# One exponential for both heads in the second application of a graph attention kernel, issued behind the first tanh of the next recomputed step

## The chip, the cores and the metric

The kernel runs on one NeuronCore of a Trainium2 chip. The metric is the device time of one execution in microseconds, taken as the median of several runs. Before the change three runs gave 2485.97 us as the median, from 2481.36 to 2486.21.

## The reference

`x` is 4096 x 256 and `adj` a 4096 x 4096 pattern of zeros and ones with ones on the diagonal. A graph attention layer with four heads of 64 columns is followed by three hops of a graph convolution. What matters here is the attention, which is formed once and applied twice:

```python
Xw  = einsum('hnd,hde->hne', Xh, W)
sig = sigmoid(f1[:, :, None] + f2[:, None, :])      # f1 of the row, f2 of the column
att = masked_softmax(adj * sig, adj != 0)            # both masks are adj here
Xa  = einsum('hij,hjd->hid', att, Xw)                # first application
emb = mlp_block(batchnorm(Xa))
Y   = einsum('hij,hjd->hid', att, emb)               # second application
out = mlp_block(elu(Y @ W.T))
x   = layernorm(x + out)
x   = layernorm(x + x @ w0 + adj @ x @ w1 + adj @ adj @ x @ w2 + adj @ adj @ adj @ x @ w3)
```

The unnormalised weight of a pair of nodes is exp(sigmoid(f1 + f2)) where `adj` is one, and zero elsewhere. With sigmoid(z) = 0.5 + 0.5 tanh(z / 2), and since a constant factor drops out of a softmax, the kernel forms it as tanh, then exp with a scale of 0.5, then a multiplication with the mask. The division by the sums of the weights is done afterwards.

## The kernel before, in words

The attention is cut into 4 **blocks** (two halves of 2048 rows, times two pairs of heads). In a block the 4096 columns are gone through in 32 **steps** of 128 columns: 8 iterations `j` of 4 steps `t` = 0 to 3. A step's weights are a tile `ring[:, t]` of 128 columns by two heads by 2048 rows, so `ring` has four slots, one for each `t`, and a slot is used again one iteration later. A step takes this way:

- ScalarE (ACT) writes tanh of one head into the slot (line 682), then that of the other head, then the exponential in place (line 668 for both heads at once, 128 x 4096, or line 691 for one head, 128 x 2048).
- VectorE (DVE) multiplies the slot with the mask, one instruction for each head (line 875), and copies the 128 x 128 left operand of the matmul into `lhs[:, t]` (line 881).
- TensorE (PE) contracts the slot into the sums in PSUM (line 466, eight matmuls of 512 columns, which the trace shows as 16 records; in the first application another eight for the denominators, line 472). After the last one the semaphore `contracted[t]` goes up.

In the **first application** (`a == 0`) all 128 steps are made this way. The exponential of a step stands behind the first tanh of the step after it (lines 685 to 687). The masked weights of the odd steps (t = 1, 3) are also written to DRAM by SyncE (SP). In the **second application** (`a == 1`) the odd steps are read back from DRAM (2 MB each, line 375), and only the even ones (t = 0, 2) are recomputed: 64 steps, two in each of 32 iterations. TensorE takes them in the order 0, 1, 2, 3.

The order on each engine is written out by hand; between the engines there are counting semaphores:

- ACT may write the first tanh of a step into slot t when TensorE is done with the step that was there an iteration before (line 676, `contracted[t]`).
- An exponential waits until both tanhs of its own step have written (`tanh_done`).
- The masks wait for the exponential (`exp_done`) and for the mask's load (`mask_in`). In the second application each head has its own exponential before the change and the mask of a head waits for that one alone (line 874).
- TensorE waits for both masks of the step, or for the load from DRAM on odd steps, and for `lhs_ready`.
- SP issues the load of an odd slot when TensorE has released it (line 374), and the next byte mask of an even step when the masks before it are done (line 381), all in one queue.

At the beginning of each block but the first, ACT also makes an exponential of a finished block's sums (`elu_exps`, line 761) and issues the loads of `f1_rows` for the block after (line 657); DVE scales the sums (line 1064). The whole second application ends when TensorE has contracted step 3 of the last iteration.

Of the kernel before, what the change touches and what calls it, by code (L numbers as in the profile page):

```python
# [19 lines left out]
ACT = mybir.ActivationFunctionType  # L20
# [16 lines left out]
STEPS = 4  # L37
ITERS = NT // STEPS
APP = BLOCKS * ITERS
# [13 lines left out]
def gnn_kernel(nc, x, xT, adjT, head_w, head_wT, v1, v2_row, params, enc_wT, dec_wT, hop_w, out):  # L53
# [53 lines left out]
    ring = att("ring", [P, STEPS, 2, SPAN])  # L107
# [41 lines left out]
    with ctx:  # L149
# [6 lines left out]
        def slots(name, n=2):  # L156
            return [sem(f"{name}{i}") for i in range(n)]
# [24 lines left out]
        tanh_done = slots("tanh_done", STEPS)  # L182
        exp_done = slots("exp_done", STEPS)
# [450 lines left out]
        def _(act):  # L634
# [18 lines left out]
            def load_f1(b):  # L653

                half, q = b // PAIRS, b % PAIRS
                for hh in range(2):
                    act.dma_start(f1_rows[:, q, hh], f1_dram[2 * q + hh, half * SPAN:(half + 1) * SPAN]
                                  .partition_broadcast(P)).then_inc(f1_in[hh], 16)
# [5 lines left out]
            def exps(use, t):  # L664

                both = ring[:, t].rearrange("p h i -> p (h i)")
                act.wait_ge(tanh_done[t], 2 * use + 2)
                act.activation(both, both, ACT.Exp, scale=0.5).then_inc(exp_done[t], 1)  # L668

            def scores(a, b, j, t):  # L670


                q, it = b % PAIRS, b * ITERS + j
                use = a * APP + it

                act.wait_ge(contracted[t], use + START)
                if t % 2:
                    act.wait_ge(spilled[t], 16 * it + START)
                for hh in range(2):
                    if isinstance(j, int):  # L680
                        act.wait_ge(f1_in[hh], 16 * (a * BLOCKS + b + 1))
                    act.activation(ring[:, t, hh], f1_rows[:, q, hh], ACT.Tanh,  # L682
                                   bias=f2_half[:, ds(j * STEPS + t, 1), 2 * q + hh], scale=0.5
                                   ).then_inc(tanh_done[t], 1)
                    if a == 0 and hh == 0 and (b or t or not isinstance(j, int) or j):

                        exps(use if t else use - 1, (t - 1) % STEPS)
                if a == 1:
                    for hh in range(2):
                        act.wait_ge(tanh_done[t], 2 * use + hh + 1)  # L690
                        act.activation(ring[:, t, hh], ring[:, t, hh], ACT.Exp, scale=0.5).then_inc(exp_done[t], 1)  # L691

            def mlp(tag, bias):


                s = chunk[tag]

                def prepare(ch, c):
                    if tag == "enc":
                        for q in range(PAIRS):  # L700
                            here = hT[:, q, ds(ch * CHUNK, CHUNK)]
                            ins = act.activation(here, here, ACT.Identity, bias=norm[:, 3, q:q + 1],
                                                 scale=norm[:, 2, q:q + 1])
                        ins.then_inc(s["cin"][c], 1)

                def chunk_elu(i, c):
                    act.wait_ge(s["mm"][c], i + 1 + START)
                    act.wait_ge(s["h"][c], i + START)
                    for o in range(PAIRS):
                        src = chunk_ps[c][:, o * BANK:(o + 1) * BANK]  # L710
                        act.activation(cexp[:, c, o], src, ACT.Exp, bias=par[:, bias, o:o + 1])
                        ins = act.activation(crelu[:, c, o], src, ACT.Relu, bias=par[:, bias, o:o + 1])
                    ins.then_inc(s["act"][c], 1)

                prepare(0, 0)
                prepare(1, 1)
                with act.Fori(0, CHUNKS // 2 - 1) as i:
                    for c in range(2):
                        prepare(2 * i + 2 + c, c)
                        chunk_elu(i, c)  # L720
                for c in range(2):
                    chunk_elu(CHUNKS // 2 - 1, c)
# [3 lines left out]
            for b in range(BLOCKS):  # L726
                for t in range(STEPS):
                    scores(0, b, 0, t)
                    if t == 1:
                        if b == 0:  # L730

                            for c in range(2):
                                act.wait_ge(set_mm[c], CHUNKS // 2 + START)
                                act.wait_ge(f1_stored[c], 16 * CHUNKS // 2 + START)

                        load_f1((b + 1) % BLOCKS)
                with act.Fori(1, ITERS) as j:
                    if b == 0:

                        act.wait_ge(f2_ready, j + 1)  # L740
                    for t in range(STEPS):
                        scores(0, b, j, t)
# [2 lines left out]


            for t in (0, 2):
                scores(1, 0, 0, t)
            act.wait_ge(weights_in, SETUP_LOADS + 3 * 16)
            act.wait_ge(coefficients_ready, 1)  # L750
            mlp("enc", PARAMS.index("enc_mlp_b"))
# [5 lines left out]
            def elu_exps(b):  # L757

                half, q = b // PAIRS, b % PAIRS
                act.wait_ge(evacuated, BLOCKS + b + 1)  # L760
                act.activation(inv_blk[:], hT[:, q, half * SPAN:(half + 1) * SPAN], ACT.Exp).then_inc(elu_exp, 1)

            for b in range(BLOCKS):
                if b:
                    for t in (0, 2):
                        scores(1, b, 0, t)
                    elu_exps(b - 1)
                if b + 1 < BLOCKS:
                    load_f1(b + 1)
                with act.Fori(1, ITERS) as j:  # L770
                    for t in (0, 2):
                        scores(1, b, j, t)
            elu_exps(BLOCKS - 1)
            mlp("dec", PARAMS.index("dec_mlp_b"))

# [37 lines left out]
        def _(dve):  # L813
# [22 lines left out]
            for h in range(H):  # L836
                a = slice(D * (h % 2), D * (h % 2 + 1))
# [29 lines left out]
            def mask_scores(a, use, t, m):  # L867

                for hh in range(2):

                    if a == 0:
                        dve.wait_ge(exp_done[t], use + 1)
                    else:
                        dve.wait_ge(exp_done[t], APP + 2 * (use - APP) + hh + 1)
                    dve.tensor_tensor(ring[:, t, hh], ring[:, t, hh], m, ALU.mult).then_inc(masked[t], 1)  # L875

            def keep_lhs(use, t, j, q):
# [111 lines left out]
            def first(b, j, t, last=False):  # L989
                half, q = b // PAIRS, b % PAIRS  # L990
                use = b * ITERS + j
                keep_lhs(use, t, j, q)
                if q == 0:

                    if t < STEPS - 1:
                        take_bytes(b, j, t + 1)
                    elif not last:
                        take_bytes(b, j + 1, 0)
                    dve.wait_ge(adj8_ready[t], half * ITERS + j + 1)
                else:  # L1000
                    dve.wait_ge(mask_in[t], 16 * (half * ITERS + j + 1))
                mask_scores(0, use, t, mask8[:, t % 2])
# [14 lines left out]
            b = BLOCKS - 1  # L1017
# [21 lines left out]
            for k in range(2):  # L1039
                with dve.Fori(k * CHUNKS // 4, (k + 1) * CHUNKS // 4) as i:  # L1040
                    for c in range(2):
                        dve.wait_ge(chunk["emb"]["mm"][c], i + START)
                        apply_bn(cin[:, c], 2 * i + c, chunk["emb"]["cin"][c])

                dve.wait_ge(mask_in[2 * k], 16 * (HALVES * ITERS + 1))
                mask_scores(1, APP, 2 * k, mask8[:, k])
# [5 lines left out]
            def second(b, j, t):  # L1052
                use = APP + b * ITERS + j
                keep_lhs(use, t, j, b % PAIRS)
                if t % 2 == 0 and (b or not isinstance(j, int) or j):
                    dve.wait_ge(mask_in[t], 16 * (HALVES * ITERS + b * ITERS + j + 1))
                    mask_scores(1, use, t, mask8[:, t // 2])
# [93 lines left out]
            for n in range(HOPS):  # L1151
                last = n == HOPS - 1
                dst = (q1, q0)[n % 2]
                with dve.Fori(0, BLOCKS) as ib:
                    for c in range(2):
                        b = n * 2 * BLOCKS + 2 * ib + c
# [118 lines left out]
```

## Time and profile before

| | |
|---|---|
| Median of three runs | 2485.97 us (2481.36 to 2486.21) |
| Profiled execution | span 2481.6 us from first to last instruction; the page gives no other time of it |
| Busy: PE, ACT, DVE | 2130.9 us (86%), 1899.8 us (77%), 1348.0 us (54%) |
| Exponentials of the second application (line 691) | 128 instructions, 236.4 us |
| Exponentials of the first application (line 668) | 128 instructions, 461.4 us |
| Tanhs of both (line 682) | 384 instructions, 746.6 us |
| Masks of both (line 875) | 384 instructions, 862.6 us |
| Second application, from its first matmul to its last | 1088.12 to 1578.92 us |

Times in a view of the trace are microseconds from the start of the span. In a timeline a row is one instruction or a run of equal ones (x2, x64), with the time from the start of the first to the end of the last; in square brackets stands how long the engine was idle before, and what released it. Two successive ScalarE instructions overlap a little, so the step from start to start is shorter than the duration of one. "PEclk" is the granted clock of TensorE as a share of 2.4 GHz: 1.00 is 2.4 GHz, 0.50 is 1.2 GHz.

### The profile page before, as it was taken

What the parts mean: (1) busy time and instruction counts of PE and PEld (TensorE: products, weight loads), DVE (VectorE), ACT (ScalarE), POOL (GpSimd) and SP (SyncE); (2) the same over time, 40 slices, a digit from 0 to 9 for tenths busy, and PEclk for the clock granted to TensorE, in tenths of its full rate; (3) what the DMA queues carried; (4) which work ended last, traced back from release to release, by engine and by line L of the source; (5) the groups of instructions that cost most, each with busy time, mean ns of one, the idle gap of its engine ahead of it and who ended that gap; (6) DMA issues with size and microseconds to landing.
All of it is one profiled execution on the core that took longest, in us unless ns stands there. A gap on an engine that the chain in (4) does not pass through costs nothing.

```text
span 2481.6 us, 28828 instructions
## 1 busy us (share of the span) xinstructions
PE 2130.9 (86%) x10052; PEld 1084.6 (44%) x10052; DVE 1348.0 (54%) x1273; ACT 1899.8 (77%) x1014; POOL 31.9 (1%) x41
## 2 busy tenths in 40 slices
PE   5777787778778777779898999869999999999997
PEld 3222222222222222243333333334688888888886
DVE  5878786679878766666666676754011111112222
ACT  4899999999999999659999999623455555555553
POOL 0000000000000000000000000011000000000000
PEclk8999999999999999889999999989999999999999
DMA  4999844479995444348888888322333333333332
GB/s 160 354 325 322 299 196 173 169 284 338 326 342 208 178 195 190 127 150 314 334 322 326 327 322 313 155 85 102 119 90 90 91 89 91 95 89 97 106 106 88
DMA packets 184073, 501.62 MB, mean 202 GB/s; under 512 B 11456, under 2 KB 126272, under 8 KB 156256
## 3 DMA queue, kind: packets, MB, share of 16 engines
q1 hardware_dynamic: 178368, 467.49, 52.8%
q10 hardware_dynamic: 2336, 16.81, 1.9%
q0 software_dynamic: 3328, 16.78, 1.7%
q8 instruction: 26, 0.43, 0.1%
q14 instruction: 15, 0.12, 0.0%
HBM read 329.00 MB, written 172.03 MB: 202 GB/s over the span
## 4 chain that ended last, share of the span: by engine, by line
issue 37%; PE 22%; ACT 17%; DVE 14%; DMA 8%; POOL 1%; DVEq 0%; SPq 0%; ACTq 0%; POOLq 0%
PE psA L466 9%; DVE ring L875 9%; ACT ring L668 7%; ACT ring L682 5%; PE psB L578 4%; PE psB L472 4%; ACT ring L691 3%; DMA mask<-adj_scratch 3%; DMA adj_scratch<-mask 2%; PE psB L466 2%; DMA out_dram<-total 1%; PE psA L435 1%; DMA cin<-in_xT 1%; DMA scores_scratch<-ring 1%; DVE hT L916 1%
## 5 line engine op out<-in xcount | busy, mean ns | idle before, releaser
L875 DVE TENSOR_TENSOR ring<-ring,mask 128x2048 f32<-128x2048 f32 x384 | 862.6, 2288 | 369.4 <-ACT ring L668 204.4
L466 PE MATMUL psA<-ring,lhs 128*64 128x512 f32 x3072 | 708.8, 607 | 239.9 <-DVE ring L875 221.1
L682 ACT ACTIVATE ring<-f_rows,f_half 128x2048 f32<-128x2048 f32 x384 | 746.6, 1990 | 43.5 <-PE psA L466 11.3
L808 ACT ACTIVATE adjr<-adj 128x2048 fp32r<-128x2048 uint8 x192 | 368.0, 1918 | 327.4 <-PE psA L607 161.3
L466 PEld LDWEIGHTS psA<-ring,lhs 128*64 128x64 f32 x3072 | 236.9, 139 | 712.5 <-issue 620.3
L668 ACT ACTIVATE ring<-ring 128x4096 f32<-128x4096 f32 x128 | 461.4, 3604 | 0.0
L607 PE MATMUL psA<-q,adjr 128*128 128x512 f32 (+1 forms) x1536 | 351.8, 390 | 3.4 <-DVE q L1139 3.4
L607 PE MATMUL psB<-q,adjr 128*128 128x512 f32 (+1 forms) x1536 | 350.1, 389 | 0.0
L607 PEld LDWEIGHTS psA<-q,adjr 128*128 128x128 f32 x1536 | 289.3, 188 | 64.6 <-ACT adjr L808 4.3
L607 PEld LDWEIGHTS psB<-q,adjr 128*128 128x128 f32 x1536 | 288.3, 188 | 59.9
L472 PE MATMUL psB<-ring,ones 128*32 128x512 f32 x2048 | 246.2, 598 | 0.0
L466 PE MATMUL psB<-ring,lhs 128*64 128x512 f32 x1024 | 228.0, 598 | 18.5 <-DVE ring L875 17.3
L691 ACT ACTIVATE ring<-ring 128x2048 f32<-128x2048 f32 x128 | 236.4, 1894 | 0.0
L1163 DVE TENSOR_TENSOR xw<-psA,xw 128x1024 f32<-128x1024 f32 x12 | 14.7, 1225 | 286.9 <-PE psA L607 286.9
L1163 DVE TENSOR_TENSOR xw<-psB,xw 128x1024 f32<-128x1024 f32 x12 | 14.7, 1225 | 275.7 <-PE psB L607 275.7
L466 PEld LDWEIGHTS psB<-ring,lhs 128*64 128x64 f32 x1024 | 79.6, 138 | 166.9 <-issue 147.5
L472 PEld LDWEIGHTS psB<-ring,ones 128*32 128x32 f32 x2048 | 53.4, 109 | 180.7 <-issue 180.7
L578 PE MATMUL psB<-hopw,x2T 128*128 128x512 f32 x256 | 113.0, 594 | 4.8 <-ACT product L791 3.6
L790 ACT ACTIVATE products<-psB 128x768 f32<-128x768 f32 x32 | 25.9, 810 | 83.0 <-PE psB L578 83.0
L987 DVE CAST mask<-mask 128x2048 uint8<-128x2048 f32 x64 | 78.3, 1223 | 13.5 <-DMA adj_scratch<-mask 8.4
L578 PEld LDWEIGHTS psB<-hopw,x2T 128*128 128x128 f32 x256 | 47.3, 190 | 60.6 <-issue 56.6
L881 DVE COPY lhs<-values 128x128 f32 (+1 forms) x256 | 50.9, 219 | 4.0 <-PE psA L466 3.8
(90 smaller groups left out, 739.6 us busy)
## 6 DMA issues: line engine op xcount, KB each, us to landing
scores_scratch<-ring SPq DMA_DIRECT2D x64, 2048.0 KB, 7.5
ring<-scores_scratch SPq DMA_DIRECT2D x64, 2048.0 KB, 8.4
mask<-in_adjT SPq DMA_DIRECT2D x64, 1024.0 KB, 8.7
adj<-adj_scratch SPq DMA_DIRECT2D x192, 256.0 KB, 2.6
mask<-adj_scratch SPq DMA_DIRECT2D x128, 256.0 KB, 6.5
f_rows<-f_scratch ACTq DMA_DIRECT2D x16, 1024.0 KB, 8.1
adj_scratch<-mask SPq DMA_DIRECT2D x64, 256.0 KB, 8.5
xw_scratch<-products POOLq DMA_DIRECT2D x8, 1536.0 KB, 5.9
```

Source lines behind the costliest of these rows:

```text
L466: mm = pe.matmul(acc[D * hh:D * hh + D, at], lhs[:, t, hh * D:(hh + 1) * D], ring[:, t, hh, at], start=first, stop=last, tile_position=(0, ...
L472: mm = pe.matmul(den[g:g + 32, k // 2 * BANK:(k // 2 + 1) * BANK], ones[:], ring[:, t, hh, k * BANK:(k + 1) * BANK], start=first, stop=las ...
L578: mm = pe.matmul(psB[:, (2 * (t % 2) + half) * BANK:(2 * (t % 2) + half + 1) * BANK], x2T[:, c, q, t * P:(t + 1) * P], hopw[:, q, half * B ...
L607: mm = pe.matmul(acc[:, m * BANK:(m + 1) * BANK], adjr[:, s, t, m * P:(m + 1) * P], src[:, ds(j, 1)].rearrange("p a k f -> p (a k f)"), st ...
L668: act.activation(both, both, ACT.Exp, scale=0.5).then_inc(exp_done[t], 1)
L682: act.activation(ring[:, t, hh], f1_rows[:, q, hh], ACT.Tanh, bias=f2_half[:, ds(j * STEPS + t, 1), 2 * q + hh], scale=0.5).then_inc(tanh_ ...
L691: act.activation(ring[:, t, hh], ring[:, t, hh], ACT.Exp, scale=0.5).then_inc(exp_done[t], 1)
L808: act.activation(adjr[:, s].rearrange("p t x -> p (t x)"), adj8[:, s], ACT.Copy).then_inc(cast_done[s], 1)
L875: dve.tensor_tensor(ring[:, t, hh], ring[:, t, hh], m, ALU.mult).then_inc(masked[t], 1)
L881: dve.tensor_copy(lhs[:, t:t + 1], values[:, ds(j * STEPS + t, 1), q * P:(q + 1) * P]).then_inc(lhs_ready[t], 1)
L987: dve.tensor_copy(mask8[:, t % 2], mask[:, t % 2]).then_inc(adj8_ready[t], 1)
L1163: dve.tensor_tensor(xw[:, c], acc[:, :, 1], xw[:, c], ALU.add).then_inc(sum1, 1)
```

## The change

In the second application the two exponentials of a recomputed step, 128 x 2048 each, become one instruction of 128 x 4096 (`exps`, as in the first application). It no longer follows the two tanhs of its own step. It stands between the first and the second tanh of the next recomputed step. The first two steps of the application, and the first of the next iteration, have no exponential behind their first tanh (`behind=False`), and the two exponentials that are left over are issued by themselves. Both masks now wait for the one exponential.

```diff
-            def scores(a, b, j, t):
+            def scores(a, b, j, t, behind=True):
...
-                if a == 1:
-                    for hh in range(2):
-                        act.wait_ge(tanh_done[t], 2 * use + hh + 1)
-                        act.activation(ring[:, t, hh], ring[:, t, hh], ACT.Exp, scale=0.5).then_inc(exp_done[t], 1)
+                    if a == 1 and hh == 0 and (t or behind):
+
+                        exps(use if t else use - 1, (t - 2) % STEPS)
...
             for t in (0, 2):
-                scores(1, 0, 0, t)
+                scores(1, 0, 0, t, behind=False)
+            exps(APP, 2)
...
-                with act.Fori(1, ITERS) as j:
+                if b == 0:
+                    for t in (0, 2):
+                        scores(1, b, 1, t, behind=False)
+                with act.Fori(1 if b else 2, ITERS) as j:
                     for t in (0, 2):
                         scores(1, b, j, t)
+            exps(2 * APP - 1, 2)
...
-                    if a == 0:
-                        dve.wait_ge(exp_done[t], use + 1)
-                    else:
-                        dve.wait_ge(exp_done[t], APP + 2 * (use - APP) + hh + 1)
+                    dve.wait_ge(exp_done[t], use + 1)
```

The rows below are ScalarE's instructions in program order, with the waits on semaphores that stand on them. The number behind a semaphore is t. A row without tiles belongs to the sequencer (it carries a wait or an address).

ScalarE, the loop over the iterations of a block in the second application, before; behind these rows follow the two exponentials of t = 2:

```order
L682 ISA [waits contracted0]
L682 ACTIVATE ring<-f_rows,f_half 128x2048
L682 ISA
L682 ACTIVATE ring<-f_rows,f_half 128x2048
L690 ISA
L691 ACTIVATE ring<-ring 128x2048 [waits tanh_done0]
L690 REGISTER_ALU
L691 ACTIVATE ring<-ring 128x2048 [waits tanh_done0]
L682 ISA [waits contracted2]
L682 ACTIVATE ring<-f_rows,f_half 128x2048
L682 ISA
L682 ACTIVATE ring<-f_rows,f_half 128x2048
```

The same loop in the change; here the whole body is shown:

```order
L682 ISA [waits contracted0]
L682 ACTIVATE ring<-f_rows,f_half 128x2048
L667 ISA
L668 ACTIVATE ring<-ring 128x4096 [waits tanh_done2]
L682 ISA
L682 ACTIVATE ring<-f_rows,f_half 128x2048
L682 ISA [waits contracted2]
L682 ACTIVATE ring<-f_rows,f_half 128x2048
L667 ISA
L668 ACTIVATE ring<-ring 128x4096 [waits tanh_done0]
L682 ISA
L682 ACTIVATE ring<-f_rows,f_half 128x2048
```

The exponential of t = 2 has moved behind the wait for `contracted0` and a tanh of the next iteration, and that of t = 0 behind the wait for `contracted2` and a tanh of t = 2.

ScalarE at the end of the last block, in the change, from the last rows of that loop on:

```order
L682 ISA [waits contracted2]
L682 ACTIVATE ring<-f_rows,f_half 128x2048
L667 ISA
L668 ACTIVATE ring<-ring 128x4096 [waits tanh_done0]
L682 ISA
L682 ACTIVATE ring<-f_rows,f_half 128x2048
L773 REGISTER_ALU
L773 COMPARE_AND_BRANCH
L668 ACTIVATE ring<-ring 128x4096 [waits tanh_done2]
L761 ACTIVATE inv_blk<-hT 128x2048 [waits evacuated]
```

The last exponential has no tanh of a later step ahead of it. On the other engines and on the DMA queues the order of the instructions stays as it was.

## Rows read from the trace of the kernel before

**Rows 1.** Windows: busy time of PE, PEld, DVE, ACT, POOL (count); clock; DMA.

```profile
1240.00:1300.00 60.00, 57.58 (x262) 19.61 (x260) 39.04 (x34) 60.00 (x33) 0.00 (x0) 1.00 0.89 327
```

**Rows 2.** Timeline of the second application, 1501 to 1524.

```profile
1501.25 3.88 ACT L682 ACTIVATE ring<-f_rows,f_half 128x2048 f32<-128x2048 f32 x2
...
1511.67 14.31 PE L466 MATMUL psB<-ring,lhs 128*64 128x512 f32 x64 [0.46 <-DVE ring L875]
...
1512.42 3.69 ACT L691 ACTIVATE ring<-ring 128x2048 f32<-128x2048 f32 x2
...
1514.35 4.49 DVE L875 TENSOR_TENSOR ring<-ring,mask 128x2048 f32<-128x2048 f32 x2 [2.55 <-ACT ring L691]
...
1516.02 3.88 ACT L682 ACTIVATE ring<-f_rows,f_half 128x2048 f32<-128x2048 f32 x2
...
1523.41 3.88 ACT L682 ACTIVATE ring<-f_rows,f_half 128x2048 f32<-128x2048 f32 x2
```

**Rows 3.** Timeline of the start of the second application, 1088 to 1100.

```profile
1088.12 21.18 PE L466 MATMUL psA<-ring,lhs 128*64 128x512 f32 x96 [2.19 <-DVE lhs L881]
...
1091.94 3.90 ACT L682 ACTIVATE ring<-f_rows,f_half 128x2048 f32<-128x2048 f32 x2 [4.84 <-PE psA L466]
...
1099.34 3.88 ACT L682 ACTIVATE ring<-f_rows,f_half 128x2048 f32<-128x2048 f32 x2
```

**Rows 4.** Timeline of the first application, 700 to 708.

```profile
700.30 3.88 ACT L682 ACTIVATE ring<-f_rows,f_half 128x2048 f32<-128x2048 f32 x2
700.50 4.49 DVE L875 TENSOR_TENSOR ring<-ring,mask 128x2048 f32<-128x2048 f32 x2 [1.53 <-ACT ring L668]
...
704.09 3.60 ACT L668 ACTIVATE ring<-ring 128x4096 f32<-128x4096 f32 x1
...
705.14 3.65 PE L466 MATMUL psA<-ring,lhs 128*64 128x512 f32 x16 [1.79 <-DVE ring L875]
...
707.59 3.88 ACT L682 ACTIVATE ring<-f_rows,f_half 128x2048 f32<-128x2048 f32 x2
707.79 4.49 DVE L875 TENSOR_TENSOR ring<-ring,mask 128x2048 f32<-128x2048 f32 x2 [1.52 <-ACT ring L668]
```

**Rows 5.** PE timelines: first matmuls behind long pauses, both applications.

```profile
302.27 5.16 PE L466 MATMUL psA<-ring,lhs 128*64 128x512 f32 x16 [5.03 <-DVE inv_den L934]
...
535.65 6.22 PE L466 MATMUL psA<-ring,lhs 128*64 128x512 f32 x16 [5.02 <-DVE inv_den L934]
...
774.02 6.50 PE L466 MATMUL psA<-ring,lhs 128*64 128x512 f32 x16 [5.03 <-DVE inv_den L934]
...
1226.58 8.94 PE L466 MATMUL psB<-ring,lhs 128*64 128x512 f32 x32 [5.55 <-DVE ring L875]
...
1242.55 7.09 PE L466 MATMUL psB<-ring,lhs 128*64 128x512 f32 x32 [0.16 <-DVE ring L875]
...
1351.96 9.39 PE L466 MATMUL psA<-ring,lhs 128*64 128x512 f32 x32 [5.34 <-DVE ring L875]
```

**Rows 6.** Windows of PE alone: length, busy (count), clock, DMA share, GB/s.

```profile
690.00:720.00 30.00, 22.31 (x130) 1.00 0.90 316
...
1223.50:1224.00 0.50, 0.00 (x0) 0.53 0.58 242
...
1230.00:1230.50 0.50, 0.50 (x4) 0.64 0.77 260
```

**Rows 7.** Waits in the second application: total us, times, longest.

```profile
DVE ring L875 <- DMA mask<-adj_scratch: 24.2, 8, 4.5
```

**Rows 8.** The page's DMA issues.

```profile
ring<-scores_scratch SPq DMA_DIRECT2D x64, 2048.0 KB, 8.4
...
mask<-adj_scratch SPq DMA_DIRECT2D x128, 256.0 KB, 6.5
```

**Rows 9.** Timeline: the last matmuls of the second application.

```profile
1564.97 13.95 PE L466 MATMUL psB<-ring,lhs 128*64 128x512 f32 x64 [1.89 <-DVE ring L875]
```

## The prediction

> **What bounds the kernel now.** I read the page for the place of the second application, then its windows, then its timeline. In 60 us of its steady part ScalarE is busy for 60.00 us and TensorE for 57.58, with the DMA engines at 0.89 [rows 1]. So ScalarE sets the pace, with TensorE a few per cent behind. In the timeline the first tanh of a step starts at 1501.25, 1516.02 and 1523.41 [rows 2]: an iteration of two recomputed steps takes 14.77 us, a step 7.385. TensorE needs 14.31 of them for its four steps, 3.58 each [rows 2].
>
> The reader is to see how much room there is behind an exponential. The step whose first exponential starts at 1512.42 is masked from 1514.35 to 1518.84 [rows 2]. TensorE takes about 3.82 us from its start on a step to the tanh that waits for it: at the start of the application it begins at 1088.12, and the tanh that waits for the first step runs at 1091.94 [rows 3]. So that slot is free at about 1518.84 + 0.15 + 3.82 = 1522.8, and its next tanh starts at 1523.41 [rows 2]. The loop from exponential through masks and matmuls back to the tanh of the same slot is closed with only some 0.6 us to spare.
>
> **The change, part by part.**
>
> *The exponentials.* Two of 128 x 2048 take 1516.02 - 1512.42 = 3.60 us from start to the next tanh [rows 2]. One of 128 x 4096 takes 707.59 - 704.09 = 3.50 [rows 4]. With its tanhs a step is 7.29 us in the first application (707.59 - 700.30 [rows 4]) against 7.385. This is a gain of 0.10 us a step on ScalarE, at most 6 us over 64 steps, if ScalarE stays the bound.
>
> *Where the exponential stands.* ScalarE now runs: tanh of slot 0, exponential of slot 2, second tanh of slot 0, tanh of slot 2, exponential of slot 0, second tanh of slot 2, and again. The tanh of slot 0 needs slot 0 contracted, and that needs the exponential of slot 0, of which only one second tanh lies between. The exponential of slot 2, which depends on none of this, is queued behind that waiting tanh. There are only two slots to recompute into, so there is no other work for ScalarE.
>
> The cycle from one first tanh to the next first tanh, worked out:
> - tanh to exponential: half of 704.09 - 700.30, 1.90 us [rows 4]
> - exponential's start to the first mask's start: 707.79 - 704.09 = 3.70 [rows 4]
> - the first mask's start to the matmuls' start: 705.14 - 700.50 = 4.64 [rows 4]
> - matmuls' start to the waiting tanh: 3.82 [rows 3]
>
> That is 14.06 us for each recomputed step where it was 7.385. Counted from the exponential's start the tanh can go after 3.70 + 4.64 + 3.82 = 12.16 us, and ScalarE has 3.50 + 1.90 = 5.40 us of work for them: it stands still for 6.8 us in every step.
>
> *TensorE's clock.* TensorE now works on two steps and then pauses for 14.06 - 7.09 = 7.0 us. Five pauses of 5.0 to 5.6 us stand in the trace, and behind each the matmuls are slower: a step of 3.65 us [rows 4] took 5.16, 6.22 and 6.50, and two steps of 7.09 took 8.94 and 9.39 [rows 5], so 1.51, 2.57, 2.85, 1.85 and 2.30 more. The granted clock went from 1.00 to 0.50 in the pause, about 1223.7, and back at about 1230.2, 3.6 us behind the restart at 1226.58 [rows 5, 6]. Pauses of 1.8 us as at 705.14 leave it at 1.00 [rows 4, 6]. The new pause is longer than the five, so I take a fall in every cycle, at about the mean of the five (2.22), 2.3 us. All of it lies in the step that the tanh waits for, since a step at 1.2 GHz takes longer than any of those slow stretches. The cycle is 16.36 us. The bounds for this term are 1.5 and 2.85 from the rows, below them nothing (the clock stays up), above them 3.65 (the whole step at half speed).
>
> The Trainium skill (TensorE: Matmul & The Clock Gate, "What's actually happening") says the opposite of the size: the ramp penalty is under 1% of a typical kernel's span and not worth a model. By it this term would be an estimated 25 us at most, and the sum about 2900. The rows above speak against it here, as the pause comes back in every cycle.
>
> *The cover.* Loads of odd slots are issued when TensorE has released the slot, land 8.4 us later [rows 8] and are needed a whole iteration later, now 33 us: hidden. SP's queue has the byte masks behind the same waits, 6.5 us [rows 8] with more than 10 to spare. DVE's waits for them, 24.2 us in 8 times [rows 7], mostly at block ends, go, but the cycle swallows that; they are in the old time that I compare with. `elu_exps` and the two load issues of a block's start fall into the new stand of ScalarE, and DVE's scaling and ELU between two masks likewise: nothing. If the cycle were short again, each would cost its 2 to 4 us three times. The three exponentials around the encoder, before the application, are followed by a wait for the encoder: nothing.
>
> *The sum.* The start is as before: TensorE's first four steps are ready at 1088.12, and the tanhs and exponential that follow are not bound by the new order. The tanh of slot 2 in the second iteration waits for the third step, 1088.12 + 3.82 + 2 x 3.58 = 1099.1 (before, 1099.34 [rows 3]). From it to the same tanh in the last of 32 iterations there are 60 cycles: 60 x 16.36 = 981.6, so 2080.7. Then exponential, masks and the start of the last four steps: + 1.90 + 3.70 + 4.64 = 2090.9. The four steps take 13.95 [rows 9] + 2.3: 2107.2. The exponential of slot 2 that is left over is masked in time for them. Before, this point was 1564.97 + 13.95 = 1578.92 [rows 9]. The change costs **528 us**. The profiled span is 2481.6; the median of the runs is 2485.97, 4.4 above. Against the median: **3014 us**, 21% slower.
>
> **The rivals.**
>
> *A: the clock stays up.* The same stall without the term of 2.3: 61 x 2.3 = 140 less, 2874. For it: in the first application TensorE pauses in every step at full clock. Against it: those pauses are 1.8 us, and every one of 5 us cost something.
>
> *B: the other side.* If ScalarE remains the bound, the step goes to 7.29 us and the kernel gains 6 us: 2480. For it: ScalarE is the saturated engine, and this order does run without a stop in the first application. Against it: there a slot comes back after four recomputed steps, 29 us, here after two. The point that decides is whether 12.16 us fit into what ScalarE has to do in that time, 5.40; they are short by 6.8. The Trainium skill (Perfetto Trace Analysis, "Optimizing Scalar/DVE Operations") has the rule for this side: group into larger operations where the engine is saturated, for some 93 ns each on ScalarE; 64 of them would be an estimated 6 us, which agrees with 0.10 us a step in rows 2 and 4.
>
> *C: the clock does not come back within the step.* A loss of 3.65 in each cycle instead of 2.3: 61 x 1.35 = 82 more, 3096. For it: the cycle is periodic, and the slow stretch may fall the same way each time. Against it: the longest of the five is 2.85.
>
> That the merged instruction or the order does not come about is excluded by the program order of ScalarE; what may be off is a hidden term in the cycle, of 0.15 us or so, 9 us in all.
>
> **How the numbers follow.** The forecast with a loss between 1.5 and 2.85 gives 3014 - 61 x 0.8 = 2965 to 3014 + 61 x 0.55 = 3048, and 9 us more on each side for the cycle: 2956 to 3057. It has 0.82. A has 0.06, C 0.06, B 0.02, and 0.04 is for a cost that I do not see. The range reaches over the forecast's bounds part of the way to A and C: 2945 to 3080. Of a change smaller than 0.2%, some 5 us, a measurement of this kernel tells nothing. B lies at that limit, so I split its 0.02 and some of the unseen: faster 0.02, same 0.01, slower 0.97.
>
> **What would show it.** Right: in the changed profile the waits of line 682 for TensorE's line 466 rise from a few to about 60, of some 7 to 10 us each; the merged exponentials take 3.6 us; first tanhs are 16 us apart; the two steps of TensorE take about 9.4 us with pauses of 7; the granted clock in the second application is around 0.7 to 0.85; DMA falls to half. ScalarE's busy time falls by some 6 to 12 us while the span grows. The first application and all behind the second keep their lengths. Wrong: a cycle of 14 us with the clock at 1.00 (A), of 17.7 (C), or ScalarE still busy all the time in the second application (B).

## The result, and the profile after

The changed kernel takes 3020.12 us (median of four runs, 3019.81 to 3020.74), against 2485.61 for the kernel before on the same chip: a ratio of 1.216, 95% interval 1.214 to 1.217. The forecast was 3014, with a range of 2945 to 3080.

The profiled execution has a span of 3018.1 us, 536.5 more than before. From its first to its last matmul the second application took 490.8 us and now takes 2112.96 - 1085.73 = 1027.2, which is 536.4 more. So the whole loss lies there. From the page of the changed kernel, busy times, the granted clock in 40 slices, and the groups that answer to the kernel before:

```profile
PE 2280.0 (76%) x10052; PEld 1113.3 (37%) x10052; DVE 1347.8 (45%) x1273; ACT 1900.6 (63%) x950; POOL 32.0 (1%) x41
```

```profile
PEclk8999999999999987777777777777899999999999
...
L876 DVE TENSOR_TENSOR ring<-ring,mask 128x2048 f32<-128x2048 f32 x384 | 862.6, 2288 | 905.1 <-ACT ring L668 904.8
...
L682 ACT ACTIVATE ring<-f_rows,f_half 128x2048 f32<-128x2048 f32 x384 | 752.8, 1990 | 560.3 <-PE psA L466 274.7
L668 ACT ACTIVATE ring<-ring 128x4096 f32<-128x4096 f32 x192 | 691.4, 3601 | 0.1
```

ScalarE has 64 fewer instructions and the same busy time as before. It now stands idle for TensorE ahead of its tanhs, and VectorE for the exponential ahead of its masks. Two cycles of the second application in the timeline:

```profile
1502.42 9.71 PE L466 MATMUL psB<-ring,lhs 128*64 128x512 f32 x32 [6.88 <-DVE ring L876]
...
1508.87 2.00 ACT L682 ACTIVATE ring<-f_rows,f_half 128x2048 f32<-128x2048 f32 x1 [9.21 <-PE psB L466]
1510.77 3.60 ACT L668 ACTIVATE ring<-ring 128x4096 f32<-128x4096 f32 x1
...
1514.28 1.99 ACT L682 ACTIVATE ring<-f_rows,f_half 128x2048 f32<-128x2048 f32 x1
1514.48 4.49 DVE L876 TENSOR_TENSOR ring<-ring,mask 128x2048 f32<-128x2048 f32 x2 [11.84 <-ACT ring L668]
...
1519.12 9.89 PE L466 MATMUL psB<-ring,lhs 128*64 128x512 f32 x32 [6.99 <-DVE ring L876]
...
1525.74 2.00 ACT L682 ACTIVATE ring<-f_rows,f_half 128x2048 f32<-128x2048 f32 x1 [9.47 <-PE psB L466]
```

These rows are to be read as one loop: tanh at 1508.87, exponential 1.90 later, first mask 3.71 later, matmuls 4.64 later, next first tanh 6.62 later. On this loop each engine waits for the one before it; the second tanh and the second step's matmuls run beside it. Where the kernel before had TensorE busy for 14.31 of 14.77 us [rows 2], it now pauses 7 us in each cycle, and ScalarE stands 9 us. The waits of the whole application, and its mean row in the windows (busy times in the order of rows 1):

```profile
DVE ring L876 <- ACT ring L668: 699.4, 62, 12.3
...
ACT ring L682 <- PE psA L466: 274.7, 32, 9.6
ACT ring L682 <- PE psB L466: 258.3, 30, 9.7
```

```profile
1090.00:2108.00 1018.00, 595.35 (x2008) 184.23 (x2006) 312.55 (x256) 464.12 (x189) 0.00 (x0) 0.74 0.42 152
```

62 waits of a tanh for TensorE, 533 us together, take up what the kernel lost. No wait of VectorE for a mask's load is left (24.2 us before [rows 7]). The granted clock is 0.74. Where it falls and comes back shows in half-microsecond windows (length, PE busy, clock, DMA share, GB/s); a clock between 1.00 and 0.50 means that it changed inside the window:

```profile
1500.50:1501.00 0.50, 0.00 (x0) 0.91 0.99 426
...
1507.50:1508.00 0.50, 0.50 (x4) 0.76 0.00 0
...
1514.50:1515.00 0.50, 0.00 (x0) 0.57 1.05 360
```

The two steps before 1502.42 ended at 1495.54, those from 1502.42 at 1512.13. The clock is still at 1.00 then, falls 5.4 us into the first pause and 2.4 us into the second, and stays at 0.50 for 5.3 us from the restart at 1502.42. All of that lies in the first of the two steps, the one that the tanh at 1508.87 waits for.

### The profile page after: what moved, and what is told of

The parts are those of the page before. It is cut to its first block, busy times and chain, and to the rows that moved or that the text cites. A ratio compares the mean times of both kernels' runs of the same rounds, so it can differ in the third digit from the quotient of the medians.

```text
span 3018.1 us, 28729 instructions
## 1 busy us (share of the span) xinstructions
PE 2280.0 (76%) x10052; PEld 1113.3 (37%) x10052; DVE 1347.8 (45%) x1273; ACT 1900.6 (63%) x950; POOL 32.0 (1%) x41
## 4 chain that ended last, share of the span: by engine, by line
issue 36%; PE 27%; ACT 16%; DVE 15%; DMA 5%; DVEq 1%; ACTq 1%; POOL 0%; SPq 0%; POOLq 0%
ACT ring L668 14%; PE psA L466 12%; DVE ring L876 11%; PE psB L466 7%; PE psB L578 3%; PE psB L472 3%; DMA adj_scratch<-mask 2%; DMA scores_scratch<-ring 1%; ACT ring L682 1%; DMA out_dram<-total 1%; PE psA L435 1%; DMA cin<-in_xT 1%; DVE hT L917 0%; DVE cexp L914 0%; PE psB L451 0%
## 5 line engine op out<-in xcount | busy, mean ns | idle before, releaser
L466 PE MATMUL psA<-ring,lhs 128*64 128x512 f32 x3072 | 782.1, 659 | 431.8 <-DVE ring L876 414.3
L682 ACT ACTIVATE ring<-f_rows,f_half 128x2048 f32<-128x2048 f32 x384 | 752.8, 1990 | 560.3 <-PE psA L466 274.7
L668 ACT ACTIVATE ring<-ring 128x4096 f32<-128x4096 f32 x192 | 691.4, 3601 | 0.1
L466 PEld LDWEIGHTS psA<-ring,lhs 128*64 128x64 f32 x3072 | 251.5, 151 | 962.8 <-issue 795.2
L466 PE MATMUL psB<-ring,lhs 128*64 128x512 f32 x1024 | 302.4, 757 | 215.0 <-DVE ring L876 215.0
L466 PEld LDWEIGHTS psB<-ring,lhs 128*64 128x64 f32 x1024 | 93.9, 174 | 423.5 <-issue 330.3
L523 PE MATMUL psA<-hT,encw 128*128 x64 | 31.5, 648 | 8.3 <-ACT hT L701 8.3
```

The source lines that it names most:

```text
L466: mm = pe.matmul(acc[D * hh:D * hh + D, at], lhs[:, t, hh * D:(hh + 1) * D], ring[:, t, hh, at], start=first, stop=last, tile_position=(0, ...
L523: mm = pe.matmul(chunk_ps[c][:, o * BANK:(o + 1) * BANK], w[:, q, o * P:(o + 1) * P], hT[:, q, ds((2 * i + c) * CHUNK, CHUNK)], start=q == ...
```

## The experiments

The edits of the first four runs are against the changed kernel or the kernel before, as each says. The kernel before stood at 2484.85 us beside the first four and at 2483.41 beside the last three.

| Run | Median us | Ratio to before, 95% interval |
|---|---|---|
| merge_only | 2516.11 | 1.0129 (1.0113 to 1.0146) |
| order_only | 2847.56 | 1.1459 (1.1440 to 1.1478) |
| warm | 2889.65 | 1.1629 (1.1610 to 1.1649) |
| three_slots | 2492.46 | 1.0038 (1.0027 to 1.0048) |
| three_elu | 2475.53 | 0.9966 (0.9954 to 0.9979) |
| before_masks | 2472.14 | 0.9953 (0.9940 to 0.9966) |
| three_elu_masks | 2464.90 | 0.9922 (0.9909 to 0.9935) |

### merge_only: the merged exponential in its old place

```diff
                 if a == 1:
-                    for hh in range(2):
-                        act.wait_ge(tanh_done[t], 2 * use + hh + 1)
-                        act.activation(ring[:, t, hh], ring[:, t, hh], ACT.Exp, scale=0.5).then_inc(exp_done[t], 1)
+                    exps(use, t)
...
-                    if a == 0:
-                        dve.wait_ge(exp_done[t], use + 1)
-                    else:
-                        dve.wait_ge(exp_done[t], APP + 2 * (use - APP) + hh + 1)
+                    dve.wait_ge(exp_done[t], use + 1)
```

> The kernel before with the two exponentials of a recomputed step merged, but left where they stood, behind both tanhs of their own step. Theory (the place of the exponential, behind a tanh that waits for the slot, closes the loop): the masks of head 0 start 1.8 us later, so the loop over one slot takes 1.90 + 2.03 + 12.16 = 16.1 us an iteration where ScalarE alone would need 14.9 and the kernel before took 14.77; the clock stays at 1.00. At most 31 x 1.3 = 41 us slower than before, less what the waits at block ends already cost: 2505 to 2527 us. Rival (the merged instruction, because both masks wait for it, is what costs): most of the 535 us, 2900 us or more. Rival (fewer instructions help by themselves): 2480 us.

2516 us, 31 over the kernel before. TensorE's timeline of an iteration, two steps a row:

```profile
1402.59 7.09 PE L466 MATMUL psA<-ring,lhs 128*64 128x512 f32 x32 [1.39 <-DVE ring L870]
1410.20 7.09 PE L466 MATMUL psA<-ring,lhs 128*64 128x512 f32 x32 [0.53 <-DVE ring L870]
1418.60 7.09 PE L466 MATMUL psA<-ring,lhs 128*64 128x512 f32 x32 [1.31 <-DVE ring L870]
```

From 1402.59 to 1418.60 an iteration takes 16.0 us, as worked out (16.1), at full clock. So the merge alone is a loss too, and a small one: VectorE gets its first head later, and the 0.6 us that the loop had to spare [rows 2, 3] are not enough. It is 6% of what the change cost. ScalarE's waits for TensorE ahead of a first tanh, 16.7 us in the second application of the kernel before, are 40.5 us here:

```profile
ACT ring L682 <- PE psA L466: 21.7, 22, 4.8
ACT ring L682 <- PE psB L466: 18.8, 18, 5.4
```

### order_only: two exponentials in the new place

```diff
+            def exp_each(use, t):
+
+                for hh in range(2):
+                    act.wait_ge(tanh_done[t], 2 * use + hh + 1)
+                    act.activation(ring[:, t, hh], ring[:, t, hh], ACT.Exp, scale=0.5).then_inc(exp_done[t], 1)
...
-                        exps(use if t else use - 1, (t - 2) % STEPS)
+                        exp_each(use if t else use - 1, (t - 2) % STEPS)
...
-                    dve.wait_ge(exp_done[t], use + 1)
+                    if a == 0:
+                        dve.wait_ge(exp_done[t], use + 1)
+                    else:
+                        dve.wait_ge(exp_done[t], APP + 2 * (use - APP) + hh + 1)
```

The two exponentials that are left over are also issued by `exp_each`.

> The changed kernel with the exponential cut into one for each head again, in the new place behind the next recomputed step's first tanh, and the mask of a head waiting for its own exponential as before. Theory: the cycle is 1.90 + 1.93 + 4.64 + 3.82 = 12.3 us and, as TensorE pauses 5.2 us in it, 1.5 to 2.9 us more for the clock: 14.6 us a step, 2860 to 2950 us, most likely 2906. Rival (the merged instruction is what costs): 2486 us, as before.

2847.6 us: the order by itself costs 363 us, some two thirds of the change, and with the merge 535. That is below the range of the expectation. TensorE's timeline shows why:

```profile
1107.82 8.78 PE L466 MATMUL psA<-ring,lhs 128*64 128x512 f32 x32 [5.00 <-DVE ring L885]
...
1245.12 8.49 PE L466 MATMUL psA<-ring,lhs 128*64 128x512 f32 x32 [5.10 <-DVE ring L885]
...
1927.89 15.30 PE L466 MATMUL psB<-ring,lhs 128*64 128x512 f32 x64 [5.21 <-DVE ring L885]
```

Sixty cycles from 1107.82 to 1927.89 are 13.67 us each, where 14.6 was expected. The cycle at full clock was worked out as 12.3. What was too dear is the clock: two steps take 8.42 to 8.52 us in all but the first three of these cycles, up to 1.4 over 7.09, less than behind any of the five single pauses of the trace before [rows 5].

### warm: TensorE kept at work in its pause

```diff
+            def keep_warm(b):
+
+                other = (psB, psA)[b % 2]
+                for k in range(WARM):
+                    pe.matmul(other[:, (k % 4) * BANK:(k % 4 + 1) * BANK], w_sb[:, 0, :],
+                              values[:, 0:2, :].rearrange("p t f -> p (t f)"), start=True, stop=True)
...
                     with pe.Fori(1, ITERS - 1) as j:
                         for t in range(STEPS):
                             step(use + j, t, a, acc, False, False)
+                            if a and t % 2:
+                                keep_warm(b)
```

`WARM` is 6; it is also called behind a block's first four steps (from the second block on after a wait for the sums of the block before) and behind step 1 of its last iteration.

> The changed kernel with six matmuls of no use (128 x 128 weights, 512 columns, into the four banks of PSUM that the block does not use) behind every odd step of the second application, so that TensorE works through most of its pause. Theory (the clock's fall costs 2.47 us in each of 60 to 62 cycles, all of it on the loop): the granted clock is 1.00 in the second application, the cycle 14.0 us, the time 3020 - 61 x 2.47 = 2870 us. Rival (the slow matmuls lie beside other work): 3015 to 3020 us. Rival (the added matmuls run into the next step): over 3020 us.

2889.65 us, 130 below the changed kernel. TensorE's timeline, and its windows' row over 450 us with the granted clock at 0.97, where the changed kernel has 0.74:

```profile
1152.23 7.09 PE L467 MATMUL psA<-ring,lhs 128*64 128x512 f32 x32 [1.63 <-DVE ring L892]
1159.24 5.42 PE L492 MATMUL psB<-values,w_sb 128*128 128x512 f32 x12
1166.19 7.09 PE L467 MATMUL psA<-ring,lhs 128*64 128x512 f32 x32 [1.53 <-DVE ring L892]
...
1306.28 8.97 PE L467 MATMUL psB<-ring,lhs 128*64 128x512 f32 x32 [6.86 <-DVE ring L892]
1322.23 9.52 PE L467 MATMUL psB<-ring,lhs 128*64 128x512 f32 x32 [6.99 <-DVE ring L892]
```

```profile
1250.00:1700.00 450.00, 379.26 (x1348) 140.28 (x1348) 159.71 (x133) 235.97 (x97) 0.00 (x0) 0.97 0.49 177
```

With 5.42 us of added work in the pause two steps take 7.09 us again, and the cycle is 14.0 us (1152.23 to 1166.19), the 14.06 of the forecast. The added matmuls make the kernel 4.3% faster than it is without them. Of the 20 us over the expectation some 13 are the pauses that the edit leaves open: two at each of three block ends, as at 1306.28 and 1322.23, some 2 us each over 7.09. Another 3.7 lie ahead of the second application, whose first matmul runs at 1089.38 here and at 1085.73 in the changed kernel.

### three_slots: a third slot for recomputed steps

```diff
+        def slot(use, t):
+
+            if isinstance(use, int) and use >= APP and t % 2 == 0:
+                return (ring[:, 0], ring[:, 2], mask[:])[(2 * (use - APP) + t // 2) % 3]
+            return ring[:, t]
...
-                act.wait_ge(contracted[t], use + START)
+                if a == 0:
+                    act.wait_ge(contracted[t], use + START)
+                elif use - APP >= 2 or (use > APP and t):
+                    act.wait_ge(contracted[2 - t], use - (t == 0) + START)
+                elif use == APP:
+                    act.wait_ge(contracted[t], use + START)
```

Tanhs, exponentials, masks and matmuls of the second application take `slot(use, t)` for `ring[:, t]`, and their loops over the iterations are written out, so that the slot's number is known.

> The changed kernel with a third slot for recomputed steps (the float mask's 16 KB, which nothing reads in the second application), so that a first tanh waits for the step three recomputed steps earlier; the loops of the second application over the iterations are written out, on ScalarE, VectorE and TensorE. Theory: the way from an exponential's start to the tanh that waits for it stays 12.2 us, and ScalarE now has 3.50 + 1.90 + 1.90 + 3.50 + 1.90 = 12.7 us of work for that time: the stand of 7 to 9 us in each step goes away, the step takes 7.29 us, the clock stays at 1.00: 2475 to 2486 us. Rival (the order itself costs, whatever the slots): 2900 to 3020 us. Rival (16.5 us spread over one more step): two thirds of the old loop, 11 us a step, about 2690 us.

2492.46 us: of the 535 us that the change cost, 528 are gone, with the order and the merged exponential as they were. In the middle of a block a recomputed step takes what was worked out, 7.29 us, as from 1109.68 to 1116.97 in TensorE's rows (a row is a recomputed step and one that is read back).

```profile
1109.68 7.09 PE L472 MATMUL psA<-ring,lhs 128*64 128x512 f32 x32 [0.21 <-DVE ring L893]
1116.97 7.09 PE L472 MATMUL psA<-ring,lhs 128*64 128x512 f32 x32 [0.21 <-DVE ring L893]
...
1222.24 6.12 PE L472 MATMUL psB<-mask,lhs 128*64 128x512 f32 x16 [7.41 <-DVE mask L893]
```

The time is still above the range of the expectation. The pause of 7.41 us at 1222.24 comes back in three blocks, and the waits name its cause:

```profile
ACT inv_blk L777 <- DVE hT L1082: 15.9, 3, 5.3
```

ScalarE runs a step further ahead than before, and now stands for VectorE's scaled sums at a block's start.

### three_elu: the exponential of the sums one step later

```diff
                     for t in (0, 2):
                         scores(1, b, 0, t)
-                    elu_exps(b - 1)
...
                 for j in range(1 if b else 2, ITERS):
                     for t in (0, 2):
                         scores(1, b, j, t)
+                        if b and j == 1 and t == 0:
+                            elu_exps(b - 1)
```

> The run with three slots, with the exponential of a finished block's sums moved on ScalarE from behind the block's first two recomputed steps to behind the third. Theory: what kept the three slots above the kernel before is that ScalarE, now a step ahead, stands 5.3 us at that exponential in each of three blocks (15.9 us in the trace), with TensorE's pauses of 7.4 us behind them; moved, the wait is covered by 9.2 us of other work: 2474 to 2482 us, faster than before. Rival (the block ends lose this time to late masks and sums whatever ScalarE does): 2488 to 2494 us.

2475.53 us, 17 below the run before it (the kernel before itself stood 1.4 lower beside this run), and faster than the kernel before by 0.34% (0.21 to 0.46). TensorE's longest pause behind a mask goes from 7.4 to 3.7 us, so that wait was the greater part of the loss at the block ends. What is left there are VectorE's waits for the loads of masks, 41.9 us in 13 times.

### before_masks and three_elu_masks: the byte masks an iteration earlier

These two runs take the kernel before, and the run above, and load the masks of the second application one iteration earlier, into four buffers with a semaphore each. SP's loop over the iterations is written out for it, and in before_masks VectorE's too.

```diff
+            def load_mask2(it, t):
+                k = (2 * it + t // 2) % 4
+                half, j = it // ITERS // PAIRS, it % ITERS
+                sp.dma_start((mask8, inv8)[k // 2][:, k % 2].rearrange("p (h x) -> p h x", h=QUARTERS),
+                             adj8_step(half, j, t)).then_inc(mask_in[k], 16)
...
-                        at = adj8_step(half, j, t)
                         sp.wait_ge(masked[t], 2 * (APP + it))
-                        load_mask(at, t, t // 2)
+                        if it + 1 < APP:
+                            load_mask2(it + 1, t)
```

> The kernel before with the byte masks of the second application loaded one iteration earlier, into four buffers instead of two (the second pair where the denominators lay); SP's and VectorE's loops over the iterations are written out. Theory: VectorE's waits for masks (24.2 us in 8 times) go, and with them most of ScalarE's 16.7 us of standing in the second application, as ScalarE sets the pace: 2468 to 2476 us. Rival (the loads that make the masks late at the block ends make the odd slots late instead): 2480 to 2487 us.

> Both: the changed order with three slots, the moved exponential of the sums, and the masks one iteration ahead. Theory: ScalarE is never idle in the second application, 7.29 us a step: 64 steps and the three other exponentials from its first tanh there, 2458 to 2468 us. Rival (TensorE at 14.31 us an iteration, or the loads of the odd slots, are then the bound at the block ends): 2470 to 2480 us.

2472.14 and 2464.90 us, both within their ranges. In neither is a wait of VectorE for a mask's load left. ScalarE's waits for TensorE in the second application, first of the kernel before, then of before_masks:

```profile
ACT ring L682 <- PE psA L466: 11.3, 4, 4.9
ACT ring L682 <- PE psB L466: 5.4, 2, 4.7
```

```profile
ACT ring L691 <- PE psA L475: 4.8, 1, 4.8
ACT ring L691 <- PE psB L475: 1.0, 1, 1.0
```

Rows of the windows in the second application, first of before_masks, then of three_elu_masks:

```profile
1240.00:1300.00 60.00, 57.60 (x264) 19.71 (x262) 39.04 (x34) 60.00 (x33) 0.00 (x0) 1.00 0.87 321
```

```profile
1240.00:1300.00 60.00, 58.34 (x266) 21.66 (x262) 39.79 (x33) 60.00 (x26) 0.00 (x0) 1.00 0.89 327
```

ScalarE is busy all the time in these 60 us, as it was in the kernel before [rows 1], so what the earlier masks gave back lies at the block ends (from 1200 to 1240 ScalarE is busy for 39.0 us in before_masks, for 35.3 before); the second starts 26 instructions for 33. The two differ by 7.2 us over 64 steps, 0.11 us a step: what the merged exponential behind the next step's first tanh is worth where the slots suffice, as forecast from rows 2 and 4 (0.10). In the middle of a block it shows by itself: two recomputed steps take 1541.64 - 1526.87 = 14.77 us of TensorE's timeline in before_masks and 1531.23 - 1516.64 = 14.59 in three_elu_masks, 0.09 a step. The writing out of more loops is part of that difference and was not tried by itself. The last version beats both kernels, by 0.78% (0.65 to 0.91) and by 18%.

## Why the prediction was right, and where not

*The mechanism* was that of the forecast: a first tanh waits for a slot whose exponential stands right in front of it. The direct evidence is three_slots, where the same instructions in the same order run at 7.29 us a step as soon as a slot comes back a step later. Rival B failed by the point that it was to be decided by: 12.2 us do not fit into 5.4 of other work, and they do fit into 12.7.

*The two halves of the edit* were not told apart in the forecast. Run alone, the merge costs 31 us and the order 363; together they cost 535. The order takes the spare time away, and behind it each microsecond on the way from exponential to mask counts in every one of 60 cycles. The merge makes that way 3.71 us for 1.93, and the longer pause costs 1.1 more by the clock (2.49 for 1.4): 60 x (1.78 + 1.09) = 172, the 172 that lie between 363 and 535.

*The cycle* was forecast as 14.06 us at full clock; warm shows 14.0. With the clock it was forecast as 16.36; from 1106.46 to 2096.43, sixty cycles, it is 16.50. The difference, 0.14 x 60 = 8 us, is what the second application is longer than the sum. That the time missed by 6 us and not by 8 is luck: the sum adds the 4.4 us between profiled span and median of the kernel before, and in the changed kernel they lie 3020.12 - 3018.1 = 2.0 apart.

*The clock term* is the one that was mis-sized, 2.3 us from five single pauses. TensorE's timeline of the changed kernel, one row a cycle:

```profile
1602.18 9.32 PE L466 MATMUL psA<-ring,lhs 128*64 128x512 f32 x32 [6.85 <-DVE ring L876]
1618.48 9.71 PE L466 MATMUL psA<-ring,lhs 128*64 128x512 f32 x32 [6.98 <-DVE ring L876]
1635.07 9.94 PE L466 MATMUL psA<-ring,lhs 128*64 128x512 f32 x32 [6.89 <-DVE ring L876]
1651.99 10.01 PE L466 MATMUL psA<-ring,lhs 128*64 128x512 f32 x32 [6.98 <-DVE ring L876]
1668.89 10.10 PE L466 MATMUL psA<-ring,lhs 128*64 128x512 f32 x32 [6.88 <-DVE ring L876]
1685.97 8.40 PE L466 MATMUL psA<-ring,lhs 128*64 128x512 f32 x32 [6.98 <-DVE ring L876]
```

These six are 1.31 to 3.01 over the 7.09 of full clock, 2.49 on average. Warm shows that nearly all of it is on the loop: 61 x 2.49 would be 152 us, some 13 were left in the open pauses, and 130 came back. Rival A (2874) therefore failed by the clock, which warm had to hold up to come near that time, and rival C (the whole step at 1.2 GHz) by the longest row, 3.01. That the mean of five single pauses came within 0.2 of the loop is partly luck: in order_only the same estimate was 0.9 too high. The prediction reads the clock's fall as about 1223.7 and its rise as about 1230.2; a mean of 0.53 puts the fall at the start of its window [rows 6], 1223.5, and 0.64 the rise at 1230.4. No term of the sum uses them.

*The rule on the ramp*: that its penalty is under 1% of a typical kernel's span (the Trainium skill, TensorE: Matmul & The Clock Gate, "What's actually happening") does not hold for this kernel: warm took 130 us off, 4.3%. The Trainium skill (TensorE: Matmul & The Clock Gate, "HAM oscillation — how this bites in real kernels") also describes a loop in which a wait in every tile lets the clock fall, so that every tile starts slow. The trace agrees with that: two steps take over 8.3 us in each of the 60 cycles, where they take 7.09 at full clock.

*The cover* held: the loads of odd slots landed in 8.6 us, the masks' median went from 6.5 [rows 8] to 3.0 us, no mask was late, and `elu_exps` waited 14.8 us in three places without a longer cycle there.

*One step missed:* ScalarE's busy time was to fall by 6 to 12 us. It went from 1899.8 to 1900.6. The exponentials of the second application did fall, from 236.4 to 691.4 - 461.4 = 230.0. The tanhs rose from 746.6 to 752.8, since two that follow each other overlap and count 3.88 [rows 2], and two that stand apart count 2.00 and 1.99. The time on the path did not depend on it. Nor did it depend on the start: of the first two steps only the first has no exponential behind its first tanh, since behind that of the second, at 995.44, the first step's exponential follows at 997.34.

## What to carry to other kernels

Before an instruction is moved behind another that waits for a buffer, go once round the buffer's loop: the time from the moved instruction's start to the release of that buffer, against the other work that its engine has until it needs it. An order that works with four slots can be the wrong one with two, and one more slot may be worth more than the order. Where the loop does not fit, look next at what its pause does to TensorE's clock, as that is paid in every round again.

## What was not expected of the hardware

The slow stretch behind a pause was not random from cycle to cycle in these strict loops. In the changed kernel two steps take about 9.3, 9.7, 9.9, 10.0, 10.1 and 8.4 us and then the row begins anew, through four blocks (one round, from 1800.23, has five); in order_only, with a pause of 5.1 to 5.3 us, it settles at 8.4 to 8.5. A mean of single pauses was thus a poor guide to what a periodic loop pays: it was 2.22 here, against 2.49 in one loop and 1.4 in the other.
